# Query remainders by a VectorE subtraction instead of a matmul with a negative identity, in a float32 attention block

## The chip, the cores and the metric

The kernel runs on one core of a Trainium2 chip. The metric is the device time of one execution in microseconds; every time below is of this core.

## The reference, cut to what matters

An adaptive layer norm, an attention with contextual position encoding (16 heads of 64, 4 batches of 1024 tokens) and a mixture-of-experts layer, all in float32. The change lies in how the queries of the attention are made:

```python
q = x @ Wq
kv = x @ Wkv
k, v = jnp.split(kv, 2, axis=-1)
...
sim = jnp.einsum('bid,bjd->bij', q, k) * scale
sim = sim + _cope(q, sim, pos_emb)      # _cope uses q @ pos_emb and a reversed cumulative sum of sigmoid(sim)
attn = jax.nn.softmax(sim, axis=-1)
out = jnp.einsum('bij,bjd->bid', attn, v)
```

## The kernel before, in words

The program has a prologue (modulation, layer norm, transposed activations to DRAM), the near attention, an attention over the whole row that is skipped unless a flag asks for it, and the feed-forward stage. The near attention takes most of the time and holds the change.

It works on 32 pairs of heads (8 pairs a batch). A pair has 4 units, each one head and one half of the tokens (4 tiles of 128 queries against 1024 keys). The order is written out by hand as slots, one unit further each: in a slot TensorE computes the scores of one unit (`pe_scores`, two score banks used in turn), and the logits and products with the values of the unit three before it. ScalarE evicts scores and takes exponentials. VectorE does, for the slot's unit, the maxima of the scores (`dve_top`), and for the unit before it the position encoding, with masked copies (`dve_move`), products (`dve_products`) and scans. GpSimd computes two subtractions a tile for the same unit (`pool_fractions`). The first 32 slots (pairs 0 to 7) and the last (pairs 24 to 31) are written out, the ones between them run in a loop. I count slots of a pair from one: in the first, `SHARE` puts the two value projections, in the second the first half of the next pair's queries, in the third the second half and two position tables (E), in the fourth the two key halves.

Scores are computed with float32r operands, which carry fewer bits than float32. Queries and keys are therefore split into a rounded part `hi` and a remainder `lo`, and both parts are multiplied. A projection ends in the single PSUM bank `pM`. ScalarE copies it to `hi` (for queries to `raw` too, in float32, for the tables E); then TensorE adds `hi` times a negative identity to the bank (`pe_remainder`), which leaves the remainder, and ScalarE copies that to `lo` (`act_remainder`). SyncE's DMAs (`place_parts`) place both parts in the tiles `qs` and `ks` from which the scores are computed. The next projection may use the bank when `proj_set` has been raised.

Semaphores that matter: `S_ready` (scores computed), `S_read` (evicted), `S_max` (maximum taken), `hi_set`, `lo_mm` and `proj_set` (the three steps of a projection). In `pe_scores` the wait `ge(pe, S_max, i - 1)` holds the scores of a tile until the maximum of the tile two before it has been taken.

Of the kernel before, what the change touches and what calls it, by code (L numbers as in the profile page):

```python
# [4 lines left out]
FP32 = mybir.dt.float32  # L5
# [4 lines left out]
ALU = mybir.AluOpType  # L10
ACT = mybir.ActivationFunctionType
# [198 lines left out]
def near_attention(nc, m, blk, hT_d, Wq, Wkv, attnT_d, sums_d, consts, ffn):  # L210
# [23 lines left out]
    logits_ready, exp_done, pv_done, O_copied = sem("logits_ready"), sem("exp_done"), sem("pv_done"), sem("O_copied")  # L234
    stored = sem("stored")
    loaded, tokens = [sem("loaded_even"), sem("loaded_odd")], sem("tokens")
    proj_mm, proj_set, hi_set, lo_mm = sem("proj_mm"), sem("proj_set"), sem("hi_set"), sem("lo_mm")
    placed = [sem("placed_first"), sem("placed_second")]

    USES = [("q", 0), ("q", 1), ("E", 0), ("E", 1), ("k", 0), ("k", 1), ("v", 0), ("v", 1)]  # L240
    Q_PLACED, PAIR_PLACED = 4 * 16, 12 * 16
    PJ = len(USES)
    SHARE = {1: range(0, 1), 2: range(1, 4), 3: range(4, 6), 0: range(6, 8)}
    SPLITS = {0: 0, 1: 1, 4: 2, 5: 3}
    LD = 3 * 16
    assert PB == H // 2

# [31 lines left out]
    def place_parts(sp, n, pp, i):  # L279

        what, half = USES[i]
        cols = slice(half * 512, half * 512 + 512)
        if i == 0:
            ge(sp, logits_ready, UP * CHUNKS * (n - 1))
            apart(sp, spare)
        sp.wait_ge(proj_set, PJ * n + i + 1)
        for h in range(2):
            rows = slice(h * DH, (h + 1) * DH)
            parts = [t[rows, :].bitcast(FP32) for t in (m.hi[half], m.lo[half])]
            for r in range(2):  # L290
                to = slice(r * DH, (r + 1) * DH)
                if what == "q":
                    sp.dma_start(m.qs[pp][h][to, cols].bitcast(FP32), parts[r]).then_inc(placed[half], 16)
                else:
                    for part in range(2):
                        sp.dma_start(m.ks[pp][h][part][to, cols].bitcast(FP32), parts[part]).then_inc(placed[half], 16)
# [29 lines left out]
    def pe_remainder(pe, n, i):  # L326

        what, half = USES[i]
        pe.wait_ge(hi_set, 4 * n + SPLITS[i] + 1)
        pe.matmul(m.pM[:, :], m.minus["qk".index(what)][:, :], m.hi[half][:, :], start=False, stop=True,  # L330
                  skip_group_check=True).then_inc(lo_mm, 1)

# [90 lines left out]
    def act_project(act, n, pp, i):  # L423
        act.wait_ge(proj_mm, PJ * n + i + 1)
        what, half = USES[i]
        if what in "qk":
            scale = DH ** -0.5 if what == "q" else 1.0

            ge(act, placed[half], PAIR_PLACED * n + (0 if what == "q" else Q_PLACED))
            if what == "q":  # L430
                act.activation(m.raw[half][:, :], m.pM[:, :], ACT.Copy, scale=scale)
            act.activation(m.hi[half][:, :], m.pM[:, :], ACT.Copy, scale=scale).then_inc(hi_set, 1)
            return
        elif what == "v":
            t = half * 4
            last = act.activation(m.va[pp][:, t:t + 4, :, 0:DH],
                                  m.pM[:, :].rearrange("p (t h d) -> p t h d", t=4, h=2), ACT.Copy)
        else:
            t = half * 4
            last = act.activation(m.tbl[pp][:, t:t + 4, :, :], m.pM[:, :].rearrange("p (t h d) -> p t h d", t=4, h=2), ACT.Copy)  # L440
        last.then_inc(proj_set, 1)

    def act_remainder(act, n, i):

        what, half = USES[i]
        act.wait_ge(lo_mm, 4 * n + SPLITS[i] + 1)
        act.activation(m.lo[half][:, :], m.pM[:, :], ACT.Copy,
                       scale=DH ** -0.5 if what == "q" else 1.0).then_inc(proj_set, 1)

# [136 lines left out]
    def dve_row_low(dve, g):  # L586

        dve.wait_ge(row_top, g + 1)
        dve.wait_ge(nf_hi, g + 1)
        dve.tensor_tensor(m.nf[:, :, 32], m.shift[:, :], m.nf[:, :, 0].bitcast(FP32), ALU.subtract).then_inc(nf_ready, 1)  # L590

    def sp_store(sp, n, g, s):
        pp, h, part = place(s)
# [17 lines left out]
    def unit(it, s, g, back):  # L611

        if isinstance(it, int) and not 0 <= it * UB + s - back < G:
            return None
        return g - back, (s - back) % UB
# [27 lines left out]
    @blk.tensor  # L643
    def _(pe):
        for i in range(6):
            pe_project(pe, 0, 0, i, 0, 1, 0)
            if i in SPLITS:
                pe_remainder(pe, 0, i)

        def turn_of(it, s):  # L650
            return PB // 2 * it + (s // UP + (1 if s % UP else 0)) // 2 + 1

        def slot(it, s, g):
            front, back, after = unit(it, s, g, 0), unit(it, s, g, 3), unit(it, s, g, 2)
            pj = project_at(it, s)
            for c in range(CHUNKS):
                if back:
                    pe_values(pe, *back, c)
                    if c + 2 < CHUNKS:
                        pe_logits(pe, *back, c + 2)  # L660
                if c == 5 and after:
                    pe_row(pe, *after, uses_before(it, s, c))
                if c in PROJECT_AT and pj and PROJECT_AT.index(c) < len(pj[2]):
                    rows = g - (1 if c > 5 else 2) if after else 0
                    pe_project(pe, pj[0], pj[1], pj[2][PROJECT_AT.index(c)], rows, turn_of(it, s),
                               it + (1 if s // UP == PB - 1 and s % UP else 0))
                if c in SPLIT_AT and pj and SPLIT_AT.index(c) < len(pj[2]) and pj[2][SPLIT_AT.index(c)] in SPLITS:
                    pe_remainder(pe, pj[0], pj[2][SPLIT_AT.index(c)])
                if c in (1, 2, 4, 5) and front:
                    pe_scores(pe, *front, PB * it + s // UP, (1, 2, 4, 5).index(c))  # L670
                if c >= 6 and after:
                    pe_logits(pe, *after, c - 6)
        run(pe, slot)
# [75 lines left out]

    @blk.vector  # L750
    def _(dve):
        def slot(it, s, g):
            front, mid = unit(it, s, g, 0), unit(it, s, g, 1)

            def top(t, *halves):
                if front:
                    dve_top(dve, *front, t, halves or (0, 1))

            def move(bit):
                if mid:  # L760
                    dve_move(dve, mid[0], bit)
            before = unit(it, s, g, 2)
            if before:
                dve_row_top(dve, *before)
            if mid:
                dve_covered(dve, mid[0])
            if before:
                dve_row_low(dve, before[0])
            if mid:
                dve_far_top(dve, *mid)  # L770
                dve_guard(dve, mid[0])
            top(0)
            top(1)
            if mid:
                dve_bits(dve, mid[0])
            move(5)
            top(2, 0)
            move(4)
            top(2, 1)
            move(3)  # L780
            top(3, 0)
            move(2)
            top(3, 1)
            move(1)
            move(0)
            if mid:
                dve_products(dve, mid[0])
                dve_bias(dve, mid[0])
            if front:
                dve_travel(dve, *front, 1)  # L790
            if mid:
                dve_logits(dve, *mid)
            if front:
                dve_travel(dve, *front, 0)
        run(dve, slot)

    @blk.sync
    def _(sp):
        load_tokens(sp, 0)
        load_pair(sp, 0, 0)  # L800
        load_pair(sp, 1, 1)
        for i in SPLITS:
            place_parts(sp, 0, 0, i)

        def slot(it, s, g):
            old = unit(it, s, g, 4)
            if old:
                sp_store(sp, PB * it + (s - 4) // UP, *old)
            if s % UP == 1 and s < UB and not (isinstance(it, int) and PB * it + s // UP + 2 >= PAIRS):
                load_pair(sp, PB * it + s // UP + 2, s // UP % 2)  # L810
            if isinstance(it, int) and it == 0:
                for part in range(2 * s, min(2 * s + 2, ffn.PARTS)):
                    ffn.load(sp, part)
            pj = project_at(it, s)
            for i in (pj[2] if pj else ()):
                if USES[i][0] in "qk":
                    place_parts(sp, pj[0], pj[1], i)
            if s == (PB - 1) * UP and not (isinstance(it, int) and it == nbody - 1):
                load_tokens(sp, it + 1)
        run(sp, slot)  # L820
        sp_store(sp, PAIRS - 1, G - 1, (G - 1) % UB)
        sp.wait_ge(stored, 32 * G)
# [1268 lines left out]
```

## Time and profile before

| what | value |
|---|---|
| median of 3 runs (lowest to highest) | 3057.47 us (3056.57 to 3058.26) |
| the profiled execution | 3057.24 us |
| its span, first to last instruction | 3055.6 us |
| TensorE, VectorE, ScalarE, GpSimd busy | 2883.6, 2644.1, 2200.1, 686.4 us |
| mean granted TensorE clock | 0.978 of full speed |

The near attention fills the span from about 81 us to 2622 us. Busy shares are of the whole span; what one engine waits for is read from the rows of a stretch.

### The profile page before, as it was taken

To read this page: it belongs to the slowest core of one execution; us is meant where nothing else is said; L and a number is where in the kernel's file an instruction comes from. 1 tells how busy PE (TensorE), PEld (TensorE's weight loads), DVE (VectorE), ACT (ScalarE), POOL (GpSimd) and SP (SyncE) were. 2 spreads that over 40 slices of the span, in tenths; PEclk is the share of its full clock that TensorE was granted. 3 is DMA by queue.
4 is the path that set the end of the run, shared out by engine and by line. 5 is a ranking of instruction groups with operands and counts; after the bars stand their busy time and mean duration, and the time that the engine had idled before them with its cause. 6 is when DMAs were issued, how large, how long until landed. Compare 5 with 4: busy or idle time off the path is not lost. (4 is left out here: it accounts for less than half of the span.)

```text
span 3055.6 us, 47571 instructions
## 1 busy us (share of the span) xinstructions
PE 2883.6 (94%) x11826; PEld 1766.5 (58%) x11826; DVE 2644.1 (87%) x5184; ACT 2200.1 (72%) x4310; POOL 686.4 (22%) x1160
## 2 busy tenths in 40 slices
PE   4599999999999999999999999999999998499998
PEld 4356666666666666656666666666666664255554
DVE  5399999999999999999999999999999999166666
ACT  2378888888888888878888888888888887233332
POOL 0022222222222222222222222222222222133333
PEclk7799999999999999999999999999999999799999
DMA  3422222222222222222222222222222220344452
GB/s 131 110 55 54 54 54 54 55 68 54 55 54 55 54 54 55 68 56 55 54 55 54 55 54 68 54 54 54 54 54 54 49 49 8 74 105 111 106 105 61
DMA packets 183267, 193.21 MB, mean 63 GB/s; under 512 B 20696, under 2 KB 123232, under 8 KB 181984
## 3 DMA queue, kind: packets, MB, share of 16 engines
q1 hardware_dynamic: 181472, 186.12, 25.6%
q0 software_dynamic: 1536, 4.20, 0.4%
q8 instruction: 94, 1.54, 0.2%
q14 instruction: 165, 1.35, 0.1%
HBM read 63.89 MB, written 25.69 MB: 29 GB/s over the span
## 5 line engine op out<-in xcount | busy, mean ns | idle before, releaser
L381 PE MATMUL n_pO<-n_pr,n_va 128*65 128x512 f32 x2048 | 1053.7, 596 | 35.2 <-ACT n_oraw L474 21.5
L468 ACT ACTIVATE n_pr<-n_pT 128x512 f32<-128x512 f32 x1024 | 611.7, 597 | 155.5 <-PE n_pT L367 95.1
L483 POOL TENSOR_TENSOR n_wX<-n_T,n_C 128x184 f32<-128x184 f32 x512 | 282.1, 551 | 1740.3 <-DVE n_T L525 1337.1
L344 PE MATMUL n_pS<-n_ks,n_qs 128*128 128x512 f32 x2048 | 596.2, 413 | 19.2 <-DVE n_fmax L511 12.8
L363 PE MATMUL n_pT<-n_qs,n_ks 128*128 128x512 f32 x1024 | 514.7, 583 | 0.0
L542 DVE COPY_PREDICATED n_X<-n_T,n_X 128x720 f32<-128x720 uint8 (+2 forms) x384 | 418.3, 1089 | 18.1
L372 PEld LDWEIGHTS n_pT<-ident,n_zs 128*128 128x128 f32 x2048 | 256.4, 141 | 298.8 <-issue 277.9
L344 PEld LDWEIGHTS n_pS<-n_ks,n_qs 128*128 128x128 f32 x2048 | 364.3, 191 | 92.2 <-issue 25.4
L381 PEld LDWEIGHTS n_pO<-n_pr,n_va 128*65 128x65 f32 x2048 | 264.1, 136 | 227.5 <-issue 93.6
L542 DVE COPY_PREDICATED n_X<-n_high_bits,n_X 128x608 f32<-128x608 uint8 (+2 forms) x384 | 370.3, 964 | 7.8 <-DVE n_T L532 5.1
L459 ACT ACTIVATE n_zs<-n_zs,n_shift 128x512 f32<-128x512 f32 x512 | 353.4, 719 | 0.0
L511 DVE TENSOR_REDUCE n_fmax<-n_pS 128x1 f32<-128x840 f32 x256 | 257.3, 1027 | 103.2 <-ACT n_zs L394 101.0
L363 PEld LDWEIGHTS n_pT<-n_qs,n_ks 128*128 128x128 f32 x1024 | 191.9, 190 | 255.1 <-issue 254.4
L486 POOL TENSOR_TENSOR n_vX<-n_C,n_T 128x183 f32<-128x183 f32 x512 | 280.0, 547 | 228.2 <-DVE n_X L542 228.2
L372 PE MATMUL n_pT<-ident,n_zs 128*128 128x128 f32 x2048 | 308.0, 273 | 0.0
L394 ACT ACTIVATE n_zs<-n_pS 128x512 f32<-128x512 f32 x512 | 306.8, 599 | 0.0
L312 PE MATMUL n_pM<-n_hTb,n_wd 128*128 128x512 f32 x512 | 246.1, 604 | 19.4 <-DMA n_wd<-in_L_attn_Wkv_dram 17.4
L392 ACT ACTIVATE n_gates<-n_pS 128x184 f32<-128x184 f32 x512 | 167.9, 328 | 92.8 <-PE n_pS L344 85.3
L496 DVE TENSOR_TENSOR_SCAN n_C<-n_gates,n_cap 128x370 f32<-128x370 f32 x256 | 233.8, 914 | 0.2 <-ACT n_gates L399 0.2
L1801 PE MATMUL pE<-w_ew,h2T 128*128 128x512 f32 x512 | 232.8, 598 | 0.0
L565 DVE TENSOR_TENSOR_SCAN n_U<-n_wX,n_vX 128x740 f32<-128x740 f32 x128 | 217.6, 1700 | 12.1 <-issue 0.9
L367 PE MATMUL n_pT<-n_rb,n_onesR 128*128 128x512 f32 x512 | 200.6, 392 | 0.0
(138 smaller groups left out, 3878.8 us busy)
## 6 DMA issues: line engine op xcount, KB each, us to landing
n_ks<-n_hi SPq DMA_DIRECT2D x256, 128.0 KB, 2.4
n_ks<-n_lo SPq DMA_DIRECT2D x256, 128.0 KB, 2.4
n_qs<-n_hi SPq DMA_DIRECT2D x128, 128.0 KB, 2.4
n_qs<-n_lo SPq DMA_DIRECT2D x128, 128.0 KB, 2.4
attnT_scratch<-n_oraw SPq DMA_DIRECT2D x128, 128.0 KB
aT<-attnT_scratch SPq DMA_DIRECT2D x32, 512.0 KB, 4.4
rc<-recip_scratch SPq DMA_DIRECT2D x64, 256.0 KB, 8.9
n_wd<-in_L_attn_Wkv_dram SPq DMA_DIRECT2D x64, 128.0 KB, 2.4
```

Source lines behind the costliest of these rows:

```text
L312: last = pe.matmul(m.pM[:, :], w[:, k, "qk".index(what), :], x[:, k, half * 512:half * 512 + 512], start=(k == 0), stop=(k == KC - 1))
L344: last = pe.matmul(m.pS[(s * NB + t) % 2][:, half * 512:half * 512 + 512], m.qs[pp][h][:, part * IW + t * 128:part * IW + (t + 1) * 128], ...
L363: pe.matmul(bank[:, 0:IW], ks[:, c * 128:(c + 1) * 128], m.qs[pp][h][:, part * IW:(part + 1) * IW], start=(j == 0), stop=False)
L372: last = pe.transpose(bank[:, t * 128:(t + 1) * 128], zs[s % 4][:, t, (c - FCH) * 128:(c - FCH + 1) * 128], ident[:, :])
L381: pe.matmul(m.pO[0:DH + 1, 0:IW], m.va[pp][:, c, h, :], m.pr[c % RING][:, 0:IW], start=(c == 0), stop=(c == CHUNKS - 1)).then_inc(pv_done, 1)
L394: act.activation(zs[s % 4][:, t, :], sl[:, N - ZW:N], ACT.Copy).then_inc(S_read, 1)
L459: last = act.activation(zs[s % 4][:, t, :], zs[s % 4][:, t, :], ACT.Identity, bias=m.shift[:, t:t + 1])
L468: act.activation(m.pr[c % RING][:, 0:IW], m.pT[c % 2][:, 0:IW], ACT.Exp).then_inc(exp_done, 1)
L483: gp.tensor_tensor(wX[:, t, 0:W], T[:, t, :], C[:, t, 0:W], ALU.subtract).then_inc(w_made, 1)
L486: gp.tensor_tensor(vX[:, t, 0:W - 1], C[:, t, 1:W], T[:, t, 0:W - 1], ALU.subtract).then_inc(v_made, 1)
L511: dve.reduce_max(m.fmax[s % 2][:, t:t + 1], sl[:, 0:FAR], AX, negate=True).then_inc(S_max, 1)
L542: dve.copy_predicated(X[:, :, 0:W - sh], masks[bit][:, :, 0:W - sh], X[:, :, sh:W]).then_inc(moved, 1)
```

## The change

The remainder of a query half is now VectorE's subtraction `raw - hi` in SBUF (`dve_low`), placed after the first part of tile 2's maximum. For queries ScalarE's copy to `hi` raises `proj_set` at once; `pe_remainder` and `act_remainder` are left to the keys. SyncE waits for a new semaphore, `lo_set`, before it places a query half.

```diff
-    SPLITS = {0: 0, 1: 1, 4: 2, 5: 3}
+    SPLITS, LOWS = {4: 0, 5: 1}, {0: 0, 1: 1}
...
-        sp.wait_ge(proj_set, PJ * n + i + 1)
+        if i in LOWS:
+            sp.wait_ge(lo_set, 2 * n + LOWS[i] + 1)
+        else:
+            sp.wait_ge(proj_set, PJ * n + i + 1)
...
-            act.activation(m.hi[half][:, :], m.pM[:, :], ACT.Copy, scale=scale).then_inc(hi_set, 1)
+            act.activation(m.hi[half][:, :], m.pM[:, :], ACT.Copy, scale=scale).then_inc(proj_set if what == "q" else hi_set, 1)
...
+    def dve_low(dve, n, i):
+
+        half = USES[i][1]
+        dve.wait_ge(proj_set, PJ * n + i + 1)
+        dve.tensor_tensor(m.lo[half][:, :], m.raw[half][:, :], m.hi[half][:, :].bitcast(FP32), ALU.subtract).then_inc(lo_set, 1)
...
+        for i in LOWS:
+            dve_low(dve, 0, i)
+
...
+            def low(k):
+                if pj and k < len(pj[2]) and pj[2][k] in LOWS:
+                    dve_low(dve, pj[0], pj[2][k])
...
             top(2, 0)
+            low(0)
             move(4)
...
-        for i in SPLITS:
+        for i in (*LOWS, *SPLITS):
             place_parts(sp, 0, 0, i)
```

TensorE's instructions in the second slot of a pair, from the query projection on, before:

```order
L312 MATMUL n_pM<-n_hTb,n_wd 128x512 x2
L381 MATMUL n_pO<-n_pr,n_va 65x512
L363 MATMUL n_pT<-n_qs,n_ks 128x512 x2
L367 MATMUL n_pT<-n_rb,n_onesR 128x512
L330 MATMUL n_pM<-n_hi,n_minus 128x512
L344 MATMUL n_pS<-n_ks,n_qs 128x512 x4
```

and of the change at the same place (its lines are numbered 3 higher):

```order
L315 MATMUL n_pM<-n_hTb,n_wd 128x512 x2
L384 MATMUL n_pO<-n_pr,n_va 65x512
L366 MATMUL n_pT<-n_qs,n_ks 128x512 x2
L370 MATMUL n_pT<-n_rb,n_onesR 128x512
L347 MATMUL n_pS<-n_ks,n_qs 128x512 x4
```

The matmul with the negative identity (`n_minus`) ahead of the scores (`n_pS`) is gone; nothing else moved. VectorE's instructions in the same slot, from the maxima of tiles 0 and 1 on, before:

```order
L511 TENSOR_REDUCE n_fmax<-n_pS 128x1 x2
L532 TENSOR_SCALAR n_high_bits<-n_T 128x736
L532 TENSOR_SCALAR n_T<-n_T 128x736
L542 COPY_PREDICATED n_X<-n_high_bits,n_X 128x4x152
L515 TENSOR_REDUCE n_fmax<-n_pS 128x1
L542 COPY_PREDICATED n_X<-n_high_bits,n_X 128x4x168
```

and of the change:

```order
L514 TENSOR_REDUCE n_fmax<-n_pS 128x1 x2
L535 TENSOR_SCALAR n_high_bits<-n_T 128x736
L535 TENSOR_SCALAR n_T<-n_T 128x736
L545 COPY_PREDICATED n_X<-n_high_bits,n_X 128x4x152
L518 TENSOR_REDUCE n_fmax<-n_pS 128x1
L599 TENSOR_TENSOR n_lo<-n_raw,n_hi 128x512
L545 COPY_PREDICATED n_X<-n_high_bits,n_X 128x4x168
```

The subtraction (`n_lo`) stands between the first part of tile 2's maximum and the second masked copy, in the second and in the third slot of a pair. TensorE's first instructions in the near attention, before:

```order
L312 MATMUL n_pM<-n_hTb,n_wd 128x512 x2
L330 MATMUL n_pM<-n_hi,n_minus 128x512
L312 MATMUL n_pM<-n_hTb,n_wd 128x512 x2
L330 MATMUL n_pM<-n_hi,n_minus 128x512
L322 MATMUL n_pM<-n_steps,n_raw 128x128 x8
```

and of the change:

```order
L315 MATMUL n_pM<-n_hTb,n_wd 128x512 x4
L325 MATMUL n_pM<-n_steps,n_raw 128x128 x8
L315 MATMUL n_pM<-n_hTb,n_wd 128x512 x2
L333 MATMUL n_pM<-n_hi,n_minus 128x512
L315 MATMUL n_pM<-n_hTb,n_wd 128x512 x2
```

The two query projections now follow each other directly, each waiting only for ScalarE's copies out of the bank.

## Rows read from the trace of the kernel before

**Rows 1.** The page: engines' busy time, and the maxima's group of instructions
```profile
PE 2883.6 (94%) x11826; PEld 1766.5 (58%) x11826; DVE 2644.1 (87%) x5184; ACT 2200.1 (72%) x4310; POOL 686.4 (22%) x1160
...
L511 DVE TENSOR_REDUCE n_fmax<-n_pS 128x1 f32<-128x840 f32 x256 | 257.3, 1027 | 103.2 <-ACT n_zs L394 101.0
```

**Rows 2.** Second and third slot of pair 4: length; busy PE, PEld, DVE, ACT, POOL; PEclk
```profile
442.10:460.80 18.70, 18.70 (x79) 11.37 (x78) 18.31 (x34) 15.52 (x31) 4.23 (x8) 1.00 0.01 1
460.80:479.50 18.70, 18.37 (x77) 10.92 (x76) 18.30 (x34) 16.10 (x32) 4.25 (x8) 1.00 0.32 75
```

**Rows 3.** Timeline (start, duration, engine, [idle before]) in the filling pipeline
```profile
129.48 1.03 DVE L511 TENSOR_REDUCE n_fmax<-n_pS 128x1 f32<-128x840 f32 x1 [2.12 <-PE n_pS L344]
...
130.66 0.70 PE L344 MATMUL n_pS<-n_ks,n_qs 128*128 128x512 f32 x2 [1.20 <-DVE n_fmax L511]
```

**Rows 4.** Timeline, tile 2 in the third slot, pairs 1 and 30
```profile
232.82 1.97 DVE L511 TENSOR_REDUCE n_fmax<-n_pS 128x1 f32<-128x840 f32 x2
...
233.66 0.60 PE L372 MATMUL n_pT<-ident,n_zs 128*128 128x128 f32 x4
...
234.01 0.48 PE L344 MATMUL n_pS<-n_ks,n_qs 128*128 128x512 f32 x1
...
2466.84 1.97 DVE L511 TENSOR_REDUCE n_fmax<-n_pS 128x1 f32<-128x840 f32 x2
...
2468.01 0.47 PE L344 MATMUL n_pS<-n_ks,n_qs 128*128 128x512 f32 x1
```

**Rows 5.** Timeline of VectorE, fourth slot of pair 3, first slot of pair 4
```profile
406.34 1.03 DVE L511 TENSOR_REDUCE n_fmax<-n_pS 128x1 f32<-128x840 f32 x1 [0.66 <-ACT n_zs L394]
...
425.89 1.03 DVE L511 TENSOR_REDUCE n_fmax<-n_pS 128x1 f32<-128x840 f32 x1 [0.74 <-ACT n_zs L394]
```

**Rows 6.** Timeline, tile 2 in the third slot, pairs 8 and 23
```profile
768.04 1.97 DVE L511 TENSOR_REDUCE n_fmax<-n_pS 128x1 f32<-128x840 f32 x2
...
769.70 0.48 PE L344 MATMUL n_pS<-n_ks,n_qs 128*128 128x512 f32 x1
...
1930.12 1.97 DVE L511 TENSOR_REDUCE n_fmax<-n_pS 128x1 f32<-128x840 f32 x2
...
1931.58 0.71 PE L344 MATMUL n_pS<-n_ks,n_qs 128*128 128x512 f32 x2
```

**Rows 7.** Timeline of TensorE, third slot of pair 4
```profile
456.77 0.40 PE L330 MATMUL n_pM<-n_hi,n_minus 128*128 128x512 f32 x1
457.00 1.08 PE L344 MATMUL n_pS<-n_ks,n_qs 128*128 128x512 f32 x4
```

**Rows 8.** Timeline of VectorE, near attention and prologue
```profile
454.62 0.93 DVE L555 SCALAR_TENSOR_TENSOR n_wX<-n_wX,n_X 128x736 f32<-128x736 f32 x1
455.46 0.92 DVE L557 SCALAR_TENSOR_TENSOR n_vX<-n_vX,n_X 128x732 f32<-128x732 f32 x1
...
26.68 0.69 DVE L197 SCALAR_TENSOR_TENSOR w_gates<-sgn,mag 128x512 f32<-128x512 f32 x1
```

**Rows 9.** Timelines of GpSimd and VectorE, second slot of pair 4
```profile
447.63 0.51 POOL L483 TENSOR_TENSOR n_wX<-n_T,n_C 128x184 f32<-128x184 f32 x1 [1.78 <-DVE n_X L542]
...
447.95 0.97 DVE L542 COPY_PREDICATED n_X<-n_high_bits,n_X 128x672 f32<-128x672 uint8 x1
```

**Rows 10.** Timeline of SyncE's queue, third slot of pair 4
```profile
470.21 0.60 SPq L293 DMA_DIRECT2D n_qs<-n_lo  x1
```

**Rows 11.** Timeline of the near attention's start
```profile
92.43 0.79 PE L330 MATMUL n_pM<-n_hi,n_minus 128*128 128x512 f32 x1 [1.17 <-ACT n_hi L432]
...
93.91 3.78 PE L312 MATMUL n_pM<-n_hTb,n_wd 128*128 128x512 f32 x4 [0.69 <-ACT n_lo L447]
...
123.31 2.05 PE L344 MATMUL n_pS<-n_ks,n_qs 128*128 128x512 f32 x4 [6.09 <-DMA n_ks<-n_lo]
...
134.71 0.50 PE L330 MATMUL n_pM<-n_hi,n_minus 128*128 128x512 f32 x1 [1.18 <-ACT n_hi L432]
...
137.82 0.93 DVE L525 SCALAR_TENSOR_TENSOR n_T<-n_U 128x736 f32<-128x736 int16 x1 [2.39 <-ACT n_U L406]
```

More of the change, by code:

```diff
@@ L236, in near_attention @@
     loaded, tokens = [sem("loaded_even"), sem("loaded_odd")], sem("tokens")
-    proj_mm, proj_set, hi_set, lo_mm = sem("proj_mm"), sem("proj_set"), sem("hi_set"), sem("lo_mm")
+    proj_mm, proj_set, hi_set, lo_mm, lo_set = sem("proj_mm"), sem("proj_set"), sem("hi_set"), sem("lo_mm"), sem("lo_set")
     placed = [sem("placed_first"), sem("placed_second")]
@@ L328, in pe_remainder @@
         what, half = USES[i]
-        pe.wait_ge(hi_set, 4 * n + SPLITS[i] + 1)
+        pe.wait_ge(hi_set, 2 * n + SPLITS[i] + 1)
         pe.matmul(m.pM[:, :], m.minus["qk".index(what)][:, :], m.hi[half][:, :], start=False, stop=True,
@@ L445, in act_remainder @@
         what, half = USES[i]
-        act.wait_ge(lo_mm, 4 * n + SPLITS[i] + 1)
+        act.wait_ge(lo_mm, 2 * n + SPLITS[i] + 1)
         act.activation(m.lo[half][:, :], m.pM[:, :], ACT.Copy,
@@ L751, in _ @@
     def _(dve):
+        for i in LOWS:
+            dve_low(dve, 0, i)
         def slot(it, s, g):
-            front, mid = unit(it, s, g, 0), unit(it, s, g, 1)
+            front, mid, pj = unit(it, s, g, 0), unit(it, s, g, 1), project_at(it, s)
+            def low(k):
+                if pj and k < len(pj[2]) and pj[2][k] in LOWS:
+                    dve_low(dve, pj[0], pj[2][k])
             def top(t, *halves):
```

## The prediction, made before the change was run

> **What bounds the kernel now.** I began with the page: TensorE is busy 94% of the span and VectorE 87% [rows 1]. Shares over the whole span do not say which of the two sets the pace of the near attention, so I asked slot by slot. In the second and third slot of a pair, those in which the queries' projections run, TensorE is busy 18.70 and 18.37 us, VectorE 18.31 and 18.30 us of 18.7 us each [rows 2]. Both are as good as full, and the question is where one holds the other.
>
> The place where VectorE holds TensorE is the pair of score banks: the scores of tile 2 of a unit may start only when VectorE has taken the maximum of tile 0. In the empty pipeline at the start this wait is bare: the maximum starts at 129.48 and lasts 1.03 us, so it ends at 130.51, and the scores begin at 130.66 after 1.20 us idle [rows 3]. 0.15 us is thus the shortest distance from the end of a maximum to the scores that wait for it.
>
> I then measured that distance at tile 2 of the third slot for every pair, which the page does not do. The steady program is in three parts: pairs 0 to 7 and 24 to 31 are written out, pairs 8 to 23 run in a hardware loop. In the 15 written-out pairs with a successor to project (0 to 7 and 24 to 30) it is 0.15 to 0.16 us each time: pair 1 has 232.82 + 1.03 = 233.85 against 234.01, pair 30 has 2467.87 against 2468.01 [rows 1, 4]. That is the floor. TensorE shows almost no idle time for it: the scores follow the transposes before them by 0.35 us [rows 4], which is also what they take in the loop, where there is room. So in these pairs the two chains end together, and neither alone can be shortened with effect. VectorE's chain starts where it last waited: on tile 1 of the fourth slot it waits 0.66 us, and on tile 1 of the first slot 0.74 us [rows 5], both for scores just computed. From the latter on it runs without a stop through the rest of the first slot, all of the second, and the start of the third up to the maximum of tile 0.
>
> In the loop the same distance is 769.70 - 769.07 = 0.63 us in pair 8 and 1931.58 - 1931.15 = 0.43 us in pair 23 [rows 6]; over the 16 pairs it averages 0.60. Less the floor, VectorE has 0.45 us to spare there.
>
> **The change part by part.** Taken away, twice a pair: one 128x512 matmul with the negative identity on TensorE and one 0.6 us eviction on ScalarE. Added: one 128x512 float32 subtraction of two SBUF tiles on VectorE, between the first part of tile 2's maximum and the next masked copy. No DMA is added, moved or enlarged; SyncE only waits for another semaphore.
>
> TensorE's saving: the remainder starts at 456.77 and the scores behind it at 457.00, so 0.23 us each, not the 0.40 us of its own row [rows 7]. Both lie between VectorE's wait in the first slot and tile 2 of the third slot. They let TensorE arrive 0.46 us earlier at a place where it then waits for VectorE. I count them at nothing in the steady state. ScalarE's 0.6 us: it is busy 15.5 and 16.1 of 18.7 us [rows 2], and its work here waits for TensorE or VectorE. Nothing too. If VectorE were not in the way, the gain would be 31 x 0.46 = 14.3 us.
>
> VectorE's price: no subtraction of this size stands in the near stage. The nearest rows are products of two SBUF tiles: at 736 elements the next instruction starts 0.84 us behind (454.62 to 455.46), though the row is 0.93 long [rows 8]. Between 512 elements (0.69, row 26.68 [rows 8]) and 840 (1.027 [rows 1]) an element costs 1.03 ns, so 224 elements less take off 0.23 us: 0.61 us a subtraction. The bounds are 0.53 us, which is 512 elements at 1.03 ns and no fixed part, and 0.69 us, the whole length of the 512-element row. I take 0.61, since the 0.84 us are of the same kind of instruction in the same surroundings.
>
> The Trainium skill ("VectorE: DVE Perf Modes", section on the DRAIN you can't avoid) says that the next VectorE instruction starts only when the pipe of the one before has emptied. The trace disagrees: the second product starts 0.09 us before the first one's row ends [rows 8]. By that rule the price would be the full 0.69 us and the sum below 31 x 0.08 = 2.5 us higher.
>
> Of the two subtractions, the one in the second slot lies wholly on VectorE's chain to tile 2 of the third slot. It counts in full in the 15 written-out pairs: 15 x 0.61 = 9.2 us. In the 16 loop pairs the spare 0.45 us takes part of it: 16 x 0.16 = 2.6 us. The one in the third slot stands behind the maximum of tile 0. It makes VectorE late for the fourth slot, where 0.66 us of waiting takes it up, and what is left over would meet 0.74 us more in the first slot [rows 5]. It counts nothing; without that cover it would be another 9 us.
>
> The wait that is added is for ScalarE's copy to the rounded part. TensorE's remainder, which waits for the same copy, starts at 456.77 [rows 7]; VectorE would come to its subtraction only about 10 us later, so nothing queues behind the wait. Nor is SyncE held: in the second slot the masked copy behind the new place starts 5.9 us after the slot's start (447.95 [rows 9] after 442.1), so in the third the subtraction would run from 460.8 + 0.6 + 5.9 = 467.3 to 468, and SyncE issues the remainder of this half after the row at 470.21 [rows 10] at the earliest.
>
> The start gains. There the six projections go through one bank, one after the other: the remainder starts at 92.43 and the next projection, which waits for the eviction, at 93.91 [rows 11]. Without the pair of them the projection could start about when the remainder did: 1.48 us, twice, 3.0 us. The first scores, at 123.31, wait for the keys' placement, which hangs on this chain [rows 11], so it counts. Some of it is lost: the same matmul takes 0.79 us at 92.43 and 0.50 us at 134.71, so TensorE's clock is at its lower level early on, and the first key's steps would come to lie there; I take 0.5 us off. In the second slot of pair 0 the remainder waits 1.18 us for ScalarE and delays the scores by some 0.3 of its own 0.50 us, and VectorE idles 2.39 us for what follows from them [rows 11]: 1.5 us. Together 4.0 us gained.
>
> Sum: -4.0 + 9.2 + 2.6 = +7.8 us on the profiled execution's 3057.24 us, which is 0.2 us below the median of the runs: 3065.0 us.
>
> **The rivals.** *TensorE sets the pace and VectorE's work is hidden.* For it speaks TensorE's 94%, and that it shows hardly any idle time at tile 2. Against it: the 0.15 us floor in 15 pairs. Then -14.3 - 4.0 gives 3038.9 us. This is the case on the other side; it decides if VectorE's unseen room up to tile 2 of the third slot is above 0.61 + 0.46 us. Chance 0.12.
>
> *Slower, but by less than can be told.* The subtraction costs 0.53 us, in the loop the 0.45 us hide it but for 0.08, and the start gives 5 us: 15 x 0.53 + 16 x 0.08 - 5.0 = +4.2, or 3061.4 us. It is my own mechanism at the lower price, with the 0.5 us that I took off the start and as much again gained there. Chance 0.24.
>
> *The subtraction and GpSimd block each other.* GpSimd's product starts at 447.63 and runs until 448.14; VectorE's masked copy starts at 447.95 [rows 9], and the subtraction would start there instead. If one holds off the other for the whole instruction, a subtraction costs up to 0.61 + 0.51 = 1.12 us: 15 x 1.12 + 16 x 0.67 - 4.0 = +23.5 us, 3080.7 us. Against it: the masked copy starts while GpSimd's row still runs, and the overlap is only 0.19 us, which the copy now no longer pays. Chance 0.07. The Trainium skill ("SBUF — State Buffer", section on the two sides of SBUF) has such an exclusive lock between a GpSimd instruction and a VectorE one with two SBUF inputs, held for the whole instruction. No row here decides how much of it the subtraction would meet.
>
> **How the numbers follow.** My forecast, with 0.57: 3065.0 us, its own range 3062 to 3069. With the milder case and part of the blocking one the range is 3056 to 3074. A measurement of this kernel can tell about 0.2% (6.1 us) from no change. Taken from the median, the forecast is 1.4 us beyond that, so 0.09 of its chance falls within; with the milder case and the blocking one this gives faster 0.12, same 0.33, slower 0.55.
>
> **What would show it.** In the trace of after: tile 2's scores in the third slot 0.15 us behind the maximum in all pairs, the loop's too, and now with visible excess over 0.35 us behind the transposes; written-out pairs 0.6 us longer and loop pairs 0.16 us; VectorE's wait on tile 1 of the fourth slot down from 0.66 to about 0.05 us; the subtraction 0.69 us long with the next instruction 0.61 behind; first scores near 120.8. I am wrong if the pairs get shorter (TensorE was the bound), if VectorE's waits in the first slot vanish too (both subtractions count), or if the masked copies and GpSimd's products change in length.

## The result, and the profile after

The changed kernel takes 3069.51 us (median of 6 runs, 3064.80 to 3072.33), the kernel before 3058.06 us beside it (6 runs, 3056.57 to 3059.04). The ratio is 1.0036, with a 95% interval from 1.0023 to 1.0049: slower by 11.5 us. The forecast was 3065.0 us, within 3056 to 3074. The profiled execution took 3072.33 us, the highest of the six, so its trace overstates the difference by some 3 us.

The page of after, busy time of each engine, and the maxima's group (the answer to [rows 1]):

```profile
PE 2879.5 (94%) x11762; PEld 1754.0 (57%) x11762; DVE 2681.7 (87%) x5248; ACT 2167.3 (71%) x4246; POOL 686.3 (22%) x1160
...
L514 DVE TENSOR_REDUCE n_fmax<-n_pS 128x1 f32<-128x840 f32 x256 | 257.1, 1027 | 65.6 <-ACT n_zs L397 62.3
```

64 instructions went from TensorE, 64 from ScalarE, and 64 came to VectorE. The idle time ahead of the maxima fell from 103.2 to 65.6 us: VectorE now waits less for TensorE, and TensorE was not helped. The timeline of after, tile 2 in the third slot of pairs 1, 8 and 30 (the answer to [rows 4, 6]):

```profile
224.64 1.97 DVE L514 TENSOR_REDUCE n_fmax<-n_pS 128x1 f32<-128x840 f32 x2
...
225.15 0.60 PE L375 MATMUL n_pT<-ident,n_zs 128*128 128x128 f32 x4
225.81 0.93 PE L347 MATMUL n_pS<-n_ks,n_qs 128*128 128x512 f32 x3
...
764.81 1.97 DVE L514 TENSOR_REDUCE n_fmax<-n_pS 128x1 f32<-128x840 f32 x2
...
765.98 0.94 PE L347 MATMUL n_pS<-n_ks,n_qs 128*128 128x512 f32 x3
...
2477.79 1.96 DVE L514 TENSOR_REDUCE n_fmax<-n_pS 128x1 f32<-128x840 f32 x2
...
2478.96 0.93 PE L347 MATMUL n_pS<-n_ks,n_qs 128*128 128x512 f32 x3
```

The first maximum of the two ends 1.03 us after the row's start, and the scores follow 0.14 us behind it: 225.67 against 225.81, 765.84 against 765.98, 2478.82 against 2478.96. The floor of the 15 written-out pairs of before is now that of every pair, the loop's included. The scores start 0.66 us behind the transposes (225.15 to 225.81) where 0.35 us are enough [rows 4], and no idle time is printed for it: a wait of 0.3 us stands in no row here, since the ends of matmuls are modelled.

The timeline of VectorE in after: tiles 0 and 1 in the fourth slot of pair 3, tile 1 in the first slot of pair 4 (the answer to [rows 5]), and the subtraction in the third slot of pair 4:

```profile
397.97 2.14 DVE L514 TENSOR_REDUCE n_fmax<-n_pS 128x1 f32<-128x840 f32 x2
...
418.62 1.03 DVE L514 TENSOR_REDUCE n_fmax<-n_pS 128x1 f32<-128x840 f32 x1 [0.70 <-ACT n_zs L397]
...
460.00 0.73 DVE L599 TENSOR_TENSOR n_lo<-n_raw,n_hi 128x512 fp32r<-128x512 f32 x1
460.66 0.90 DVE L545 COPY_PREDICATED n_X<-n_high_bits,n_X 128x672 f32<-128x672 uint8 x1
```

In the fourth slot the two maxima are one merged row of 2.14 us where two without a pause take 1.97: of the 0.66 us of waiting in [rows 5] 0.17 are left. In the first slot 0.70 us stay, as forecast. The next instruction starts 0.66 us behind the subtraction (0.60 us in the loop), but it is shorter than it was, 0.90 for 0.97 us [rows 9], which makes 0.59 us net. From the first part of tile 2's maximum to its second part it is 0.59 us more than before in the median, in the loop as in the written-out pairs.

To see where the time went I took from the traces the starts of the first scores of all pairs; the length of a pair is the distance from one to the next. Below, "pairs 77.02 and 77.33" are the medians of the written-out and of the loop pairs, and "the long pairs add up to" is what all 30 take over these medians. In the two traces of before (the second is the first experiment below) and in this one:

| stretch | before | before again | after |
|---|---|---|---|
| first scores of pair 0 | 123.31 | 123.76 | 115.20 |
| length of pair 0 | 66.99 | 67.67 | 65.97 |
| median of the 14 written-out pairs 1 to 7, 24 to 30 | 76.45 | 76.45 | 77.06 |
| median of the 16 loop pairs | 77.23 | 77.23 | 77.34 |
| what the 30 pairs take over their medians, in sum | 4.6 | 4.3 | 14.3 |
| from pair 31's first scores to the end | 554.8 | 554.6 | 559.0 |

After less before is -8.1 - 1.0 + 14 x 0.61 + 16 x 0.12 + 9.7 + 4.2 = +15.3, against +15.1 between the spans. The steady pairs are what the prediction said. Two lines are not in it: single pairs that are longer than their kind, and the tail.

What lengthens single pairs is seen in pair 29. The timeline of after, SyncE's queue, ScalarE and TensorE:

```profile
2401.53 1.56 SPq L296 DMA_DIRECT2D n_qs<-n_lo  x1
...
2404.49 0.53 SPq L605 DMA_DIRECT2D attnT_scratch<-n_oraw  x1
...
2407.84 0.59 ACT L477 ACTIVATE n_oraw<-n_pO 65x512 f32<-65x512 f32 x1 [2.48 <-DMA sums_scratch<-n_oraw]
...
2408.49 1.07 PE L384 MATMUL n_pO<-n_pr,n_va 128*65 128x512 f32 x2 [2.21 <-ACT n_oraw L477]
```

A window of after behind that wait (columns as in [rows 2]):

```profile
2409.50:2412.80 3.30, 3.30 (x7) 1.85 (x6) 3.21 (x4) 1.81 (x3) 0.00 (x0) 0.50 0.18 40
```

And its DMA queues from 2400.5 to 2404 (packets, MB, share), where this row is the one beside the data's:

```profile
q8 instruction: 1, 0.02, 1.9%
```

A transfer that takes 0.60 us to issue otherwise takes 1.56; the store behind it goes out later; ScalarE's copy out of the products' bank waits for that store, and TensorE for the copy, 2.21 us. Then the granted clock is 0.50 (the lower level, 1.2 GHz) for 3.4 us. The same followed a wait of 1.90 us at 1941.17 in this trace. Beside the slow issue lies a 16384-byte instruction fetch on queue 8. Of after's 19 transfers of over 1 us in the near attention 18 lie within 0.6 us of such a fetch, of before's 17 all. Not each transfer beside a fetch is slow: 40 of after's other issues, at most 1 us long, overlap one too. The waits of TensorE show the same. On ScalarE's copy it waited in the kernel before (us in total, times, longest)

```profile
PE n_pO L381 <- ACT n_oraw L474: 21.5, 58, 1.3
```

and in the changed kernel

```profile
PE n_pO L384 <- ACT n_oraw L477: 28.3, 52, 2.2
```

### The profile page after: what moved, and what is told of

Its sections match the earlier page's. It is cut to its first block and busy times, and to the rows that moved or that the text cites. A ratio compares the mean times of both kernels' runs of the same rounds, so it can differ in the third digit from the quotient of the medians.

```text
span 3070.7 us, 47411 instructions
## 1 busy us (share of the span) xinstructions
PE 2879.5 (94%) x11762; PEld 1754.0 (57%) x11762; DVE 2681.7 (87%) x5248; ACT 2167.3 (71%) x4246; POOL 686.3 (22%) x1160
## 3 DMA queue, kind: packets, MB, share of 16 engines
q8 instruction: 95, 1.56, 0.2%
## 5 line engine op out<-in xcount | busy, mean ns | idle before, releaser
L514 DVE TENSOR_REDUCE n_fmax<-n_pS 128x1 f32<-128x840 f32 x256 | 257.1, 1027 | 65.6 <-ACT n_zs L397 62.3
L409 ACT ACTIVATE n_U<-n_C 128x370 f32<-128x370 f32 x256 | 130.2, 513 | 130.6 <-DVE n_zmax L576 96.5
```

The lines of the kernel that those rows point to most:

```text
L514: dve.reduce_max(m.fmax[s % 2][:, t:t + 1], sl[:, 0:FAR], AX, negate=True).then_inc(S_max, 1)
```

## The experiments

Times are medians, each ratio is to runs of the kernel before on the same chip. Unless said otherwise an edit is to the changed kernel.

**The kernel before, once more.** 

> The kernel before once more, for a second trace. In the first trace of it the regular pairs take 76.45 us (written out) and 77.22 us (in the loop), with 4.6 us of irregular stalls over all pairs; in the changed kernel's trace 77.06 and 77.34 us with 14.3 us of irregular stalls, first scores at 115.2 instead of 123.3 us. If the irregular stalls are a matter of chance (SyncE issues now and then a DMA 1 to 1.5 us late, and it counts only where the output's store waits behind it), this trace may have between 2 and 10 us of them, with the same regular pairs within 0.03 us. If they belong to the change, it has 4 to 6 us again. The clock's rise before the first scores should lie anywhere between 91 and 110 us if it is chance, and near 109 us if it is not.

3058.13 us, one run. The table above has its trace: the medians of the pairs repeat to 0.01 us, the start to 0.5, and the long pairs add up to 4.3 us again.

**No subtraction.** 

> The changed kernel without either subtraction: the unrounded queries are placed in the remainder's stead, so the result is not the reference's; DMAs and their sizes are the same, TensorE and ScalarE do what they do in the changed kernel. Theory (VectorE's chain from the first slot's wait to tile 2 of the third slot holds TensorE, and only the second slot's subtraction lies on it): written-out pairs 76.4 us as before, since the chain is as long as before, loop pairs 77.22 - 0.45 = 76.8 us; in all 3040 to 3048 us. Rival one (TensorE sets the pace, both subtractions are hidden): regular pairs as in the changed kernel, 77.06 and 77.34 us, and a time of 3065 to 3072 us. Rival two (TensorE alone is saved where nothing is added): written-out pairs 76.45 - 0.46 = 76.0 us, loop pairs 76.76 us, in all 3033 to 3041 us.

```diff
+    KEPT = {}
...
-            parts = [t[rows, :].bitcast(FP32) for t in (m.hi[half], m.lo[half])]
+            parts = [t[rows, :].bitcast(FP32) for t in (m.hi[half], m.raw[half] if i in LOWS and i not in KEPT else m.lo[half])]
...
-                if pj and k < len(pj[2]) and pj[2][k] in LOWS:
+                if pj and k < len(pj[2]) and pj[2][k] in KEPT:
```

3050.16 us (8 runs), ratio 0.9974 [0.9964, 0.9985]. Pairs 76.55 (76.44 those that no long wait disturbs) and 76.77. TensorE is rid of its remainders here and VectorE has nothing added, and the written-out pairs are as long as before: TensorE's 0.46 us a pair are worth nothing there. The floor holds as well. The timeline of this kernel, tile 2 in the third slot of pair 1:

```profile
228.02 1.96 DVE L515 TENSOR_REDUCE n_fmax<-n_pS 128x1 f32<-128x840 f32 x2
...
229.19 1.17 PE L348 MATMUL n_pS<-n_ks,n_qs 128*128 128x512 f32 x4
```

The first maximum ends at 228.02 + 1.03 = 229.05, 0.14 us ahead of the scores. In the loop TensorE's saving gives 0.45 us, the room that VectorE had. The time lies above the 3040 to 3048 that I expected. The long pairs add up to 8.5 us here, against 4.6 before, with no subtraction in the kernel: this part belongs to what TensorE, ScalarE or SyncE does differently.

**One of the two subtractions**, `KEPT = {0: 0}` for the one in the second slot, `{1: 0}` for the one in the third, with the rest of the edit above.

> The changed kernel with only the second slot's subtraction (first half of the queries); for the second half the unrounded queries are placed in the remainder's stead, so the result is not the reference's. Theory: as slow as the changed kernel, written-out pairs 77.0 us, loop pairs 77.3 us, 3065 to 3071 us. Rival (each subtraction costs by VectorE's busy time): half way to the kernel without subtractions, written-out pairs 76.7 us, and 3053 to 3060 us.

> The changed kernel with only the third slot's subtraction (second half of the queries); for the first half the unrounded queries are placed in the remainder's stead, so the result is not the reference's. Theory: as fast as without subtractions, written-out pairs 76.4 us, loop pairs 76.8 us, 3040 to 3048 us, with VectorE's wait on tile 1 of the fourth slot shortened from 0.7 to 0.1 us. Rival (each counts by busy time): written-out pairs 76.7 us, 3053 to 3060 us.

The second slot's alone: 3065.91 us (9 runs), 1.0030 [1.0019, 1.0040], pairs 77.02 and 77.29. The third slot's alone: 3047.57 us (6 runs), 0.9968 [0.9955, 0.9980], pairs 76.47 and 76.88 (76.75 the undisturbed ones). The first has the whole price, 77.02 - 76.44 = 0.58 us a written-out pair, the second none.

**Both in the third slot.** 

> The changed kernel with both subtractions in the third slot: that of the first half of the queries stands behind the maxima of tiles 0 and 1, a slot later than in the changed kernel, that of the second half where it was. Nothing is left out. Theory: neither lies on VectorE's chain to tile 2 of the third slot, and the two of 0.61 us fit into the 0.66 + 0.74 us of waiting in the two slots behind; written-out pairs 76.4 to 76.5 us, loop pairs 76.8 us, start 3 us earlier than in the kernel before, 5 to 10 us of irregular stalls: 3045 to 3052 us. Rival (VectorE's busy time counts wherever it stands): pairs as in the changed kernel, 77.0 and 77.3 us, 3064 to 3070 us.

```diff
             top(0)
             top(1)
+            if pj and s % UP == 2:
+                dve_low(dve, pj[0], 0)
...
-            low(0)
+            if s % UP == 2:
+                low(0)
```

3051.78 us (11 runs), 0.9980 [0.9971, 0.9989], pairs 76.47 and 76.77. Behind the maximum of tile 0 in the third slot two subtractions are as cheap as one: the waits of [rows 5] take up both. With the same instructions on every engine it is 17.7 us faster than the change, each taken against its own runs of the kernel before, and the pairs account for it: 14 x (77.03 - 76.47) + 16 x (77.33 - 76.77) = 16.8 us.

**The stores ahead of the queries' placement.** The slow issues reach TensorE only because the first query half's placement stands ahead of a store in SyncE's program. Here the kernel before, the changed kernel, and the one with both subtractions in the third slot place the first half a slot later, behind the store:

```diff
+            uses = pj[2] if pj else ()
+            if s % UP in (1, 2) and pj:
+                uses = () if s % UP == 1 else (0, *uses)
-            for i in (pj[2] if pj else ()):
+            for i in uses:
```

> The kernel before, with one thing moved on SyncE: the first query half is placed in the third slot behind the store of the output, not in the second slot, where SyncE has to wait for the logits of the pair before and the store queues behind it. Theory: ScalarE's copy of the output no longer waits for the store in the third slot, which lies on both chains; written-out pairs 76.45 - 0.35 = 76.1 us, loop pairs 77.22 - 0.5 = 76.7 us, irregular stalls from 4.5 to 1 or 2 us; 3039 to 3045 us. Rival (the wait is another's, the store's own queue or the values): no change, 3056 to 3059 us.

> The changed kernel with the same move on SyncE. Theory: SyncE's slow issues (each beside a 16 KB load of its instructions, at the same places of the program in two traces) cost only where the store stands behind them; written-out pairs 77.0 - 0.35 = 76.7 us, loop pairs 77.3 - 0.5 = 76.8 us, irregular stalls from 14 to 1 or 2 us; 3042 to 3049 us, and its times within 3 us of each other where the changed kernel's lie within 7.5 us. Rival (the irregular stalls come from VectorE's added work): 10 us or more of them stay, 3052 us or more.

> Both subtractions in the third slot, and the store ahead of the first query half's placement. Nothing is left out. Theory: the gains add, since one shortens what lies before tile 2 of the third slot and the other what lies behind: written-out pairs 76.1 us, loop pairs 76.3 us, 3026 to 3034 us, the fastest of all. Rival (VectorE, now with less time to catch up in, becomes late): written-out pairs 76.5 us or more, 3038 us or more.

| kernel | us (runs) | ratio | pairs | long pairs add up to | TensorE's wait on `n_oraw` |
|---|---|---|---|---|---|
| before, so edited | 3041.84 (5) | 0.9950 [0.9937, 0.9964] | 76.10, 76.72 | 2.1 | 5.2 |
| changed, so edited | 3049.18 (6) | 0.9968 [0.9956, 0.9980] | 76.66, 76.77 | 3.4 | 5.1 |
| both in the third, so edited | 3031.57 (5) | 0.9914 [0.9900, 0.9927] | 76.09, 76.24 | 2.9 | 4.8 |

The long pairs go from 14.3 to 3.4 us in the changed kernel, though SyncE still has 16 slow issues in the near attention, where it had 19. So they reached TensorE by way of the store. The regular pairs get shorter too, in the kernel before by 0.35 us written out and 0.5 us in the loop: TensorE's wait on `n_oraw`, 21.5 us in all in the kernel before, falls to 5.2. The store's delay was thus a part of every pair, and not of the slow issues alone. What remains between the first two is 76.66 - 76.10 = 0.56 us a written-out pair: the subtraction's price, a third time. The changed kernel's time lies just above the 3042 to 3049 that I expected, and its runs spread over 5.4 us where I expected 3. The last is the fastest, 26.5 us under the kernel before.

**SyncE's code moved.** 

> The changed kernel, with 64 transfers' worth of nothing (64 two-instruction waits that are already met) put once into SyncE's program ahead of the pairs, so that every later instruction of SyncE lies further on in its code; nothing that any engine computes or moves is changed. Theory: the irregular stalls of the changed kernel's trace (some 14 us over what its regular pairs need, beside SyncE's transfers that take 1 to 2.3 us to issue, each next to a 16384-byte instruction fetch) come from where the fetches fall in SyncE's program, and not from VectorE's added work; moved, they fall on other transfers, and the stalls change: I expect 4 to 8 us of them, with the regular pairs as in the changed kernel (77.0 us written out, 77.3 in the loop), and 3058 to 3065 us. Rival: the stalls belong to VectorE's later rows or are chance; then the slow issues change places and the time does not, 3065 to 3072 us.

```diff
             place_parts(sp, 0, 0, i)
+        for _ in range(64):
+            apart(sp, spare)
```

3069.77 us (5 runs), 1.0038 [1.0025, 1.0052]. 13 of the 19 slow transfers are slow again, about as many as when nothing is moved (14, in the last run below), the long pairs add up to 10.9 us, the pairs are 77.01 and 77.31. My theory that the fetches are SyncE's fell, and with it the 3058 to 3065 us that I expected. `apart` is one semaphore increment, not two instructions as the expectation says. But the fetches of queue 8 had moved with the work as a whole, by some 6 us like the start. They come once in some 255 matmuls and weight loads, which points to TensorE.

**TensorE's code moved.** 

> The changed kernel, with 64 semaphore increments that nothing waits for put once at the head of TensorE's program for the near attention, where TensorE stands idle for some 17 us anyway. Nothing that is computed or moved is changed. The 16384-byte instruction fetches next to which SyncE's transfers are slow to issue come about every 29 us, once in some 255 TensorE matmuls and weight loads, and moving SyncE's code by 64 instructions left 13 of the changed kernel's 19 transfers of over 1 us in place. Theory: they are fetches of TensorE's program; 64 instructions move them a quarter of a fetch, some 7 us, earlier against the work. Then at most 6 of the 19 stay in place, and the irregular stalls, 14.3 and 10.9 us in the two traces of the changed program, go elsewhere: 3 to 9 us of them, the regular pairs unchanged (77.0 and 77.3), 3058 to 3066 us. Rival: the fetches belong to another engine or the slow issues to SyncE's own state: then most of the 19 stay where they are, and the time stays at 3065 to 3072 us.

> The same with 128 increments, half a fetch or some 14.7 us. Theory: at most 6 of the 19 slow transfers stay in place, and those that are slow differ from the run with 64 too; irregular stalls 3 to 9 us, the regular pairs unchanged, 3058 to 3066 us. Rival: the slow transfers and the time stay as they are, 3065 to 3072 us. If the places move in both runs and neither time does, the fetches are TensorE's but the stalls are not theirs.

```diff
     def _(pe):
+        for _ in range(64):
+            apart(pe, spare)
         for i in range(6):
```

With 64: 3068.07 us (5 runs), 1.0040 [1.0027, 1.0054]. With 128: 3078.49 us (5 runs), 1.0071 [1.0057, 1.0085]. Of the 19 transfers that were slow none is slow in either; others are, 20 and 13. The timeline of SyncE's queue, the 1076th transfer of the program, with 64 increments:

```profile
2398.75 0.60 SPq L296 DMA_DIRECT2D n_qs<-n_lo  x1
```

and without them, in the next run below:

```profile
2399.97 1.56 SPq L296 DMA_DIRECT2D n_qs<-n_lo  x1
```

All 33 slow transfers of the two traces lie beside fetches of queue 8. The places are thus those of TensorE's program. The long pairs add up to 5.5 and 5.1 us instead of 14.3, and the regular pairs stay (77.03 and 77.29, 77.02 and 77.31). The times do not follow as I expected. The increments were not free. The timelines of the run with 64, SyncE's first load of the near attention and TensorE's first projection:

```profile
80.14 0.35 SPq L268 DMA_DIRECT2D n_hTb<-hT_scratch  x1
...
90.03 3.75 PE L315 MATMUL n_pM<-n_hTb,n_wd 128*128 128x512 f32 x4 [20.83 <-issue]
```

The projection starts 9.9 us behind that load and in the run with 128 increments 19.7 us (80.26 to 99.92): 0.15 us an increment, counted from where SyncE's work in this stage starts and not from where TensorE fell idle. Without them it starts at 87.5 to 88.1, when its weights have landed. Less the delay (2.0 and 11.9 us by the next run's 88.02), 3066.1 and 3066.6 us are left, 3 us under the changed kernel, where the traces promise 5 to 9. Each ratio's interval reaches some 4 us to either side, so these medians alone do not show that the long pairs cost anything. How much of them the median run has stays open: a trace is one run, the five runs of the next experiment differ by up to 8.5 us, and the start varies by several us besides.

**The changed kernel, once more.** 

> The changed kernel itself, once more. Theory (slow issues belong to fixed places of TensorE's program; the start is partly chance): at least 12 of the first trace's 19 slow transfers are slow again, with 10 to 15 us of irregular stalls; regular pairs 77.0 and 77.3 us; first scores near 120 us and not 115.2, since the clock's early rise was chance; the feed-forward stage 0.12 us longer a token tile, as in the other four kernels with both subtractions; 3067 to 3071 us. Rival: the 14.3 us were this one trace's chance: then fewer than 8 of the 19 return and the stalls fall to some 5 us, as with TensorE's code moved.

3069.72 us (5 runs), 1.0040 [1.0026, 1.0053]. 14 of the 19 slow transfers return, and the long pairs add up to 10.5 us. Pairs 77.02 and 77.33. The first scores are at 115.67 and not near 120 as I expected, so the early start is no accident of one trace: the granted clock rises at 92 us in both, and at 108 us in the run with SyncE's code moved, which starts its scores at 121.16. In the two traces of before it rises at 109 and 111 us. In the six other edited kernels whose TensorE has the changed kernel's start without increments, the first scores lie between 119.1 and 121.2.

## Why the prediction was right, and where it was short

**Who sets the pace.** Right. The 0.15 us floor at tile 2 of the third slot meant that VectorE held TensorE: without a subtraction and without TensorE's remainders the written-out pairs keep their 76.44 us, and with one subtraction in the second slot they take 0.58 more. That TensorE was 94% busy said nothing; its saving was lost in the written-out pairs.

**The subtraction's price.** Forecast 0.61, bounds 0.53 and 0.69. Measured 0.56 to 0.61 a pair, 0.59 on the timeline. Its 64 rows last 0.686 us in the median, and the next instruction starts before they end (460.66 against 460.73). The Trainium skill ("VectorE: DVE Perf Modes", section on the DRAIN you can't avoid) has the next instruction wait until the pipe is empty, and adds that one which is not held starts earlier. The prediction quoted the first half alone; with the second the trace agrees.

**Which of the two counts.** Right. The one in the third slot costs nothing, and of the waits that hide it the fourth slot's 0.66 us is used up to 0.17 and the first slot's 0.74 stays but for 0.04.

**The loop.** Forecast 0.16 us a pair, measured 0.11. With TensorE's remainders gone and no subtraction the loop pairs fall by 0.45 us, just the room that was read from [rows 6].

**Steady sum.** Forecast 15 x 0.61 + 16 x 0.16 = 11.8 us. With pair 0 counted at the start, 14 x 0.58 + 16 x 0.11 = 9.9 was measured, where the forecast for the same 30 pairs is 11.1.

**The start.** Forecast -4.0, of which 1.5 - 0.6 = 0.9 in pair 0, measured 1.0 there. The other 2.5 came out as 2.2 in one trace of the changed program and as 8.1 and 7.6 in two, in which TensorE's granted clock rose 16 us earlier. I had priced the shorter chain and left the clock as it was. Whether the shorter chain brings the early rise is not shown: in the kernel before with its stores moved, which has the old chain, the clock was up from 93.1 to 99.9 us too. The timeline of after:

```profile
92.50 1.98 PE L315 MATMUL n_pM<-n_hTb,n_wd 128*128 128x512 f32 x4 [1.17 <-ACT n_hi L435]
...
115.20 1.19 PE L347 MATMUL n_pS<-n_ks,n_qs 128*128 128x512 f32 x2 [6.08 <-DMA n_ks<-n_lo]
```

And that of the run with SyncE's code moved, the same matmuls:

```profile
93.04 3.78 PE L315 MATMUL n_pM<-n_hTb,n_wd 128*128 128x512 f32 x4 [1.18 <-ACT n_hi L435]
```

The four matmuls of a projection take 1.98 us in the one and 3.78 in the other, as at 93.91 in [rows 11].

**"No DMA is added, moved or enlarged; SyncE only waits for another semaphore."** This step was incomplete. Taking instructions out of TensorE's program moves its fetches against SyncE's transfers. Before, 15 of the 17 slow issues fell on the keys' placement, which nobody waits for at once; in the changed kernel 12 of the 19 fall on the queries' placement, the next loads and the stores. In the traces with TensorE's code in place the long pairs take 6 to 10 us more than before. Not all of it is TensorE's program alone: the kernels with no subtraction, with one, and with both in the third slot have the same TensorE program, and their long pairs add up to 7.7 to 8.8 us, 3 to 4 more than before. What it costs in the median is not shown; the runs with shifted code put it at 3 us, within their noise.

**The tail.** Not in the sum at all. From pair 31 on, where no query is projected, the three traces of the changed kernel with TensorE's code in place take 2.1 to 4.2 us longer. A difference of 1.8 us in VectorE's rows repeats exactly. The timeline of VectorE in the feed-forward stage, in the kernel with the second slot's subtraction alone and in that with both in the third slot:

```profile
2806.52 0.43 DVE L1910 BATCH_NORM_STATS2 st<-x 128x6 f32<-128x256 f32 x1
2807.13 0.18 DVE L1913 BATCH_NORM_AGGREGATE mv<-st 128x2 f32<-128x6 f32 x1 [0.19 <-DVE st L1910]
```

```profile
2802.72 0.43 DVE L1912 BATCH_NORM_STATS2 st<-x 128x6 f32<-128x256 f32 x1
2803.45 0.18 DVE L1915 BATCH_NORM_AGGREGATE mv<-st 128x2 f32<-128x6 f32 x1 [0.30 <-DVE st L1912]
```

0.61 and 0.73 us between the same two instructions. In every second of the 32 token tiles it is 0.727 in the median in all eight traces with both subtractions, and 0.614 in the six with one or none (16 x 0.113 = 1.8 us). From pair 31's first scores to the end the eight take 556.9 to 559.0 us, the six 553.8 to 555.4. All that the eight share there is a longer VectorE program ahead of it. The cause was not tried. (The expectation of the last run spoke of 0.12 us in every tile.)

**GpSimd.** Refuted as a cost: the masked copies of 672 columns are shorter than before (0.90 for 0.97 us at the place of [rows 9]), and GpSimd's two groups of 512 instructions take 551 and 546 ns in the mean, for 551 and 547 before, with as much busy time, 686.3 us for 686.4. The two do meet. The timeline of GpSimd in after, at the subtraction that starts at 460.00:

```profile
459.68 0.51 POOL L486 TENSOR_TENSOR n_wX<-n_T,n_C 128x184 f32<-128x184 f32 x1 [1.78 <-DVE n_X L545]
```

62 of the 64 subtractions overlap such a row, mostly by 0.19 us. The exclusive lock of the Trainium skill ("SBUF — State Buffer", section on the two sides of SBUF) would have held this one off until 460.19; as far as GpSimd's rows, which are rough, can tell, the trace disagrees, and it cost nothing that shows here.

**The other side.** TensorE as the bound was wrong for this placement, but near: it takes the second slot's subtraction put behind the third slot's first maxima. With both subtractions in the third slot the same change is faster than before (0.9980), and with the stores moved as well by 0.86%.

So the steady part was understood, and that the whole came out within 5 us was partly luck. Of the 11.5 us the steady pairs are 9.9, the start and pair 0 gave 3 to 9 back in the traces, and the long pairs and the tail, which I had not foreseen, took about as much again.

## What to carry to other kernels

When two engines are both full, look for the place where one waits at the shortest distance that the semaphores allow, and from there back to the last wait of the engine that is waited for: work put between the two counts in full, work put behind the place is free up to the next wait. A wait of 0.3 us of TensorE had no idle time printed beside it here, so compare the spacing with that of undisturbed repeats. Put the small transfers that nobody waits for behind the store that someone waits for: here that took 16 us off the kernel before, and a late issue then cost little.

## What the runs showed of the hardware

- A transfer of SyncE's can take 1.0 to 2.3 us to issue instead of 0.6 when a 16384-byte instruction fetch of queue 8 falls beside it; 18 in after did, and 40 that overlap a fetch did not. With 64 increments in TensorE's program none of the 19 slow transfers stayed slow; with 64 in SyncE's 13 did, and with nothing moved 14. The Trainium skill ("Runtime: NRT & Kernel Launch", the section on instruction fetch mechanics) has fetches in blocks of 16 KiB or 256 instructions, and their cost mostly hidden. The size and the 255 matmuls and loads between two (the median) agree with the trace; hidden it is for TensorE, but not for SyncE's transfers.
- After 2.21 us without work TensorE's granted clock was 0.50 for 3.4 us (2409.5 to 2412.9), which cost it about 1 us more: the four matmuls of a projection took 3.01 us instead of 1.88.
- A semaphore increment on TensorE is not free: 64 took 9.9 us and the next 64 again 9.9, 0.15 us each.
- With both subtractions in VectorE's program two of its instructions in a later stage lie 0.113 us further apart in every second token tile, in eight traces of eight, and with one or none in none of six. Why is not known.
